# First attention layer of a vision tower on eight cores: two heads' score, maximum and mask products issued as pairs of 64-row products

## The chip, the cores and the metric

The kernel runs on the 8 cores of one Trainium2 chip. Each core works on its own two images, and no core waits for another. The time is the device time of one execution in microseconds, taken on the slowest core; the figure of a kernel is the median of several executions. The profile is one further execution with every instruction recorded, and its page and rows are those of the slowest core of that execution (core 5).

## The reference

16 images go through a patch embedding, an attention layer with 8 heads of 8 channels under a causal mask, a mixture of experts, an attention layer with 4 heads of 16 channels without a mask, and a slice attention. Each core has two images of 1024 tokens with 64 channels. The change touches the first attention layer alone:

```python
qkv = x @ w_qkv + b_qkv
q, k, v = jnp.split(qkv, 3, axis=-1)            # 8 heads of 8 channels each
att = jnp.einsum('bhqd,bhkd->bhqk', q, k) * (1.0 / math.sqrt(HD))
causal = jnp.tril(jnp.ones((Tq, Tq), dtype=bool))
att = jnp.where(causal[None, None], att, jnp.float32(-jnp.inf))
att = jax.nn.softmax(att, axis=-1)
y = jnp.einsum('bhqk,bhkd->bhqd', att, v)
return y.transpose(0, 2, 1, 3).reshape(Bq, Tq, Cq) @ w_proj + b_proj
```

Around it stand `h = h + attn(layernorm(h))` and the same for the other layers.

## The kernel before

**Stages.** The program has five phases for each of two images: embedding (t), first attention (a), mixture of experts (m), second attention (c), slice attention (s). In the orders, `a0` is the first attention of image 0 and `a1` that of image 1. Five tables of text (`SYNC_ORDER`, `GPSIMD_ORDER`, `SCALAR_ORDER`, `TENSOR_ORDER`, `VECTOR_ORDER`) name every step of every engine in the order in which that engine issues it. An engine works strictly through its own table and waits where a semaphore says so; there is no scheduler in the chip, and work of neighbouring phases is interleaved by the tables.

**Operands.** Queries and keys are split into three bf16 parts each, so that 6 x 8 rows of parts and 3 rows for the row maximum make 51 rows for a head, kept in a block of 64 partitions. Two heads stand above each other: `qs` holds the pair of heads in partitions 0 to 63 and 64 to 127. `ks` has a column block for each head, in which the other head's 64 partitions are zero. A product over all 128 partitions therefore gives the scores of one head.

**Units.** An image's attention is cut into 4 units of 4 heads (`GH = 4`) and 512 queries (`qh` 0 or 1): units 0 and 1 have the first 512 queries, units 2 and 3 the last 512. For each unit there are three kinds of work.

- `max.k.m`: the maximum of a row of scores. TensorE writes 128 queries x w keys into a PSUM bank (`maximum`, L607), VectorE reduces the bank to one column (L747). Where the block touches the diagonal, w is 128, 256, 384 or 512, and a second product adds the mask to the last 128 columns (L610: the identity is stationary and 128 columns of `mask` stream through it). Units 0 and 1 have 16 of these, all on the diagonal; units 2 and 3 have 32, of which 16 are full blocks of 512 without a mask. After the last one, VectorE forms the negated maxima and splits them in three (`part`, five short steps, L759 to L769), TensorE turns them (`rows`, L616), ScalarE copies them (L522), and SyncE sends them by DMA into `qs` (`rows`, L414). Only then can the scores of that unit begin.
- `score.g.j`: 128 keys x w queries, transposed (L655), with a mask product (L658) on the diagonal; ScalarE takes the exponential into `probs` (L538). A step g has four of them, one for each head.
- `prod.g`: four products of 32 output rows each with the values (L636, fp32), once all four exponentials of the step are there. At a unit's end `keep` (L530), `sec` (L724), the division, and at the image's end `yt` (L730) and `proj` (L737) follow.

**Banks.** PSUM has eight banks of 512 fp32 columns. Scores go through banks 0 to 2 in turn (`SCORES = 3`): score n waits for exponential n-3. Maxima go through banks 3 to 5 in turn (the first 28 through 4, 5 and 6): maximum n waits for reduce n-3. Bank 6 gathers the output, bank 7 (`misc`) serves everything short.

**DMA.** `stack` writes the parts to HBM, `fetch` (L404, L405) reads them back as `qs` and `ks`, `fill` (L439) writes the constant rows of `ks`. Half 0 of image 0 takes a way inside the chip (`expand`, L692).

The second attention phase uses the same functions with one head at a time (`PACK = 1`, 99 rows).

## Time and profile before

| | before |
|---|---|
| median of 3 runs | 446.81 us (446.0 to 454.85) |
| profiled execution, its own time | 446.36 us |
| its span on the slowest core | 444.5 us |
| spans of the 8 cores | 439.3 to 444.5 us |
| TensorE busy (matmul) | 426.2 us, 96% |
| VectorE busy | 325.4 us, 73% |
| ScalarE busy | 273.4 us, 62% |
| GpSimd busy | 117.4 us, 26% |
| maxima reduces L747 | 320, 177.2 us |
| exponentials L538 | 320, 150.2 us |
| maximum products L607, their masks L610 | 320 and 128 records, 100.6 and 27.3 us |
| score products L655, their masks L658 | 320 and 128 records, 95.6 and 25.7 us |

The span runs from the first to the last instruction; the profiled execution's own time is 1.9 us more. An instruction's duration holds its way through the engine, so that consecutive instructions overlap in the record: the spacing of their starts is what the engine gives, and "busy" counts the union. A maximum reduce of 512 columns lasts 684 ns in the record, and four in a row take 2.48 us.

The first attention layer begins with the first maximum product at 31.28 us and ends with the last `prod` of image 1 at about 178 us. The mixture of experts, the second attention and the slice attention fill the rest.

### The profile page before, as it was taken

What the parts mean: (1) busy time and instruction counts of PE and PEld (TensorE: products, weight loads), DVE (VectorE), ACT (ScalarE), POOL (GpSimd) and SP (SyncE); (2) the same over time, 40 slices, a digit from 0 to 9 for tenths busy, and PEclk for the clock granted to TensorE, in tenths of its full rate; (3) what the DMA queues carried; (4) which work ended last, traced back from release to release, by engine and by line L of the source; (5) the groups of instructions that cost most, each with busy time, mean ns of one, the idle gap of its engine ahead of it and who ended that gap; (6) DMA issues with size and microseconds to landing.
All of it is one profiled execution on the core that took longest, in us unless ns stands there. A gap on an engine that the chain in (4) does not pass through costs nothing.

```text
span 444.5 us, 7941 instructions; the slowest of 8 cores (439.3 to 444.5 us)
## 1 busy us (share of the span) xinstructions
PE 426.2 (96%) x2912; PEld 188.2 (42%) x2912; DVE 325.4 (73%) x734; ACT 273.4 (62%) x559; POOL 117.4 (26%) x111
## 2 busy tenths in 40 slices
PE   7899899999999999999999999999899999999996
PEld 4345444554465443334333332333325422354654
DVE  1577999798889833266837999999778962799831
ACT  1252455767668788676766534688745699856532
POOL 9115002540000200162666224610020000355500
PEclk9999899999999999999999999999989999999999
DMA  7913325453000000000013310033630000000011
GB/s 207 271 48 84 61 27 176 103 114 73 3 2 3 2 3 1 1 0 2 1 38 107 82 63 1 1 73 93 157 65 3 0 3 0 2 0 1 1 26 24
DMA packets 17848, 21.37 MB, mean 48 GB/s; under 512 B 7347, under 2 KB 15195, under 8 KB 17298
## 3 DMA queue, kind: packets, MB, share of 16 engines
q1 hardware_dynamic: 17378, 19.69, 17.9%
q0 software_dynamic: 432, 1.18, 1.0%
q8 instruction: 23, 0.38, 0.3%
q14 instruction: 15, 0.12, 0.1%
HBM read 14.69 MB, written 6.13 MB: 47 GB/s over the span
## 4 chain that ended last, share of the span: by engine, by line
PE 66%; DMA 10%; DVE 8%; SPq 6%; ACT 3%; issue 3%; POOL 3%; DVEq 0%; POOLq 0%; ACTq 0%
PE banks L636 13%; PE banks L655 12%; PE banks L607 11%; PE banks L1021 5%; DMA attn_ks<-attn_stack 4%; PE banks L970 3%; DVE attn_mxp L747 2%; SPq L465 2%; DMA tok_x<-tok_x_dram 2%; POOL moe_yt L906 2%; DMA attn_stack<-attn_parts 2%; PE banks L233 2%; PE banks L1462 2%; DMA attn_qs<-attn_mrows 2%; ACT attn_probs L538 1%
## 5 line engine op out<-in xcount | busy, mean ns | idle before, releaser
L747 DVE TENSOR_REDUCE attn_mxp<-banks 128x1 f32<-128x512 f32 (+3 forms) x320 | 177.2, 603 | 23.8 <-PE banks L607 12.6
L538 ACT ACTIVATE attn_probs<-banks 128x512 f32<-128x512 f32 (+3 forms) x320 | 150.2, 538 | 57.5 <-PE banks L636 24.9
L607 PE MATMUL banks<-attn_ks,attn_qs 99*128 99x512 bf16 (+4 forms) x320 | 100.6, 356 | 5.2 <-DMA attn_ks<-attn_stack 2.5
L655 PE MATMUL banks<-attn_qs,attn_ks 99*128 99x512 bf16 (+4 forms) x320 | 95.6, 349 | 1.6 <-DMA attn_qs<-attn_mrows 0.7
L636 PE MATMUL banks<-attn_probs,attn_v 128*32 128x512 f32 (+3 forms) x640 | 72.2, 543 | 0.0
L949 ACT ACTIVATE moe_hs<-banks,moe_b 128x512 f32<-128x512 f32 x64 | 41.9, 686 | 30.6 <-PE banks L1021 26.9
L607 PEld LDWEIGHTS banks<-attn_ks,attn_qs 128*128 128x128 bf16 (+1 forms) x320 | 30.1, 98 | 60.2 <-DVE attn_mxp L747 40.8
L906 POOL TENSOR_TENSOR moe_yt<-moe_yt,moe_yw 128x512 f32<-128x512 f32 x28 | 36.1, 1288 | 63.8 <-DVE moe_yw L1123 62.6
L655 PEld LDWEIGHTS banks<-attn_qs,attn_ks 128*128 128x128 bf16 (+1 forms) x320 | 29.5, 97 | 50.7 <-ACT attn_probs L538 32.6
L76 POOL TENSOR_TENSOR norm_stat<-norm_stat,norm_mhalf 128x4 f32<-128x4 f32 x16 | 16.7, 1045 | 108.6 <-DVE norm_stat L64 108.5
L1021 PE MATMUL banks<-norm_xt,moe_w1f 64*128 64x512 f32 x128 | 42.7, 641 | 0.4 <-ACT moe_hs L949 0.4
L970 PE MATMUL banks<-moe_hs,moe_w 128*64 128x512 f32 x128 | 33.5, 608 | 0.0
L1123 DVE TENSOR_TENSOR moe_yw<-banks,moe_ws 128x512 f32<-128x512 f32 x28 | 19.1, 685 | 12.8 <-ACT moe_ws L957 6.9
L610 PE MATMUL banks<-attn_mask,identb 128*128 128x128 bf16 x128 | 27.3, 225 | 0.0
L658 PE MATMUL banks<-attn_mask,identb 128*128 128x128 bf16 x128 | 25.7, 219 | 0.0
L636 PEld LDWEIGHTS banks<-attn_probs,attn_v 128*32 128x32 f32 x640 | 14.4, 108 | 25.9 <-issue 15.7
L1249 POOL TENSOR_TENSOR sl_wn<-sl_es,sl_rs 128x512 f32<-128x512 f32 x16 | 16.6, 1042 | 23.8 <-DVE sl_rs L1498 23.6
L957 ACT ACTIVATE moe_ws<-banks 128x512 f32<-128x512 f32 x32 | 19.0, 595 | 4.2 <-PE banks L1037 4.1
L1021 PEld LDWEIGHTS banks<-norm_xt,moe_w1f 64*128 64x128 f32 x128 | 12.2, 184 | 18.0 <-ACT moe_hs L949 12.9
L259 ACT ACTIVATE tok_ab<-banks 128x512 f32<-128x512 f32 x4 | 4.1, 1032 | 21.2 <-PE banks L233 21.2
L920 POOL TENSOR_TENSOR h<-h,moe_beta 128x512 f32<-128x512 f32 x2 | 2.5, 1272 | 51.6 <-DVE norm_xc L60 51.6
L233 PE MATMUL banks<-tok_x,tok_mw 128*64 128x512 f32 x64 | 14.6, 598 | 0.5 <-DMA tok_x<-tok_x_dram 0.5
(188 smaller groups left out, 539.5 us busy)
## 6 DMA issues: line engine op xcount, KB each, us to landing
tok_x<-tok_x_dram SPq DMA_DIRECT2D x4, 1088.0 KB, 9.9
attn_stack<-attn_parts SPq DMA_DIRECT2D x11, 192.0 KB, 2.8
attn_qs<-attn_stack SPq DMA_DIRECT2D x4, 396.0 KB
...
```

What stands on the lines that cost most here:

```text
L233: r = pe.matmul(halves[64 * k:64 * k + 64, vh].rearrange("p n v -> p (n v)"), mw[:, k, j, :], xs[b][:, vh, k:k + 16, j, :], start=(j == 0) ...
L538: act_e.activation(probs[:, GH * slot + j, 0:w], scores_t[:, n % SCORES, 0:w], ACT.Exp, scale=SCALE).then_inc(exp_done, 1)
L607: r = pe.matmul(out[:, 0:w], qs[b][0:K, qt // QT, hh // PACK, P * (qt % QT):P * (qt % QT) + P], ks[b][0:K, kh, hh, 0:w], start=True, stop= ...
L610: r = pe.matmul(out[:, w - P:w], identb[:], mask[:, 0, :], start=False, stop=True)
L636: r = pe.matmul(out_t[32 * j:32 * j + 32, q0 - 512 * qh:512], vv[b][:, kt, h0 + j, :], probs[:, GH * slot + j, 0:w], start=(kt == 0), stop ...
L655: r = pe.matmul(into, ks[b][0:K, kt // 4, h0 + j, P * (kt % 4):P * (kt % 4) + P], qs[b][0:K, qh, (h0 + j) // PACK, q0 - 512 * qh:512], sta ...
L658: r = pe.matmul(into[:, 0:P], identb[:], mask[:, 1, :], start=False, stop=True)
L747: dve.tensor_reduce(mxp[:, k % 4, j, qt % QT, kh:kh + 1], banks[:, plan.bank[n], 0:w], AX.X, ALU.max)\
L906: pool.tensor_tensor(yt[:, half, :], yt[:, half, :], yw[:, p % 2, :], ALU.add).then_inc(pair_added, 1)
L949: a.activation(hs[:, n % HS, :], banks[:, ZB[n % len(ZB)], :], ACT.Relu, bias=b1[:, s % E:s % E + 1])\
L970: r = pe.matmul(banks[64 * k:64 * k + 64, YB[n % len(YB)], :], w2[:, 2 * p % E + k, :], hs[:, (2 * n + k) % HS, :], start=True, stop=True, ...
L1021: r = pe.matmul(banks[:, ZB[n % len(ZB)], :], w1f[rows, e // 2, :], norm.xt[b][rows, 4 * half:4 * half + 4, :].rearrange("p t q -> p (t q) ...
```

## The change

In the first attention layer (`PACK = 2`) a step of `maximum` or `score` now covers two heads. It issues one product over partitions 0 to 63 and one over partitions 64 to 127, each into its own bank (`K = 64`). The zero blocks of `ks` are no longer read by these products. The mask is halved along its contraction as well: `identh` and `maskh` hold rows 0 to 63 and 64 to 127 as two parts, each present in both halves of the partitions, and `masked` adds part 0 to both heads and then part 1 to both heads. A diagonal pair therefore has 2 + 4 products, where two single steps had 2 + 2.

The bank arithmetic follows. A pair of maxima waits for the later of the two banks' previous users, and a pair of scores waits with `exp_done >= n + PACK - SCORES`, so the first of the pair (n even) waits for exponential n-2. The number of banks is unchanged. The reduces and the exponentials are the same as before, in number and in shape.

Two constants are loaded in the place of one (`identh` 64 KB and `maskh` 128 KB in the place of `mask` 64 KB).

All five tables are new for the whole program. The diff, cut to its core:

```diff
     def tensor(pe):
-        K = P if PACK == 2 else R
+        K = 64 if PACK == 2 else R
+        def masked(outs, which, sem):
+            for part in range(2):
+                for a, out in enumerate(outs):
+                    rows = slice(64 * a, 64 * a + 64)
+                    r = pe.matmul(out, identh[rows, part, :], maskh[rows, part, which, :], start=False, stop=part == 1)
+                    if part:
+                        r.then_inc(sem, 1)
         def maximum(k, m):
-            n = plan.before[k] + m
-            out, before = banks[:, plan.bank[n], :], plan.bank_before[n]
+            n = plan.before[k] + PACK * m
+            before = max((x for x in plan.bank_before[n:n + PACK] if x is not None), default=None)
...
-            r = pe.matmul(out[:, 0:w], qs[b][0:K, qt // QT, hh // PACK, P * (qt % QT):P * (qt % QT) + P],
-                          ks[b][0:K, kh, hh, 0:w], start=True, stop=not diag)
+            for a in range(PACK):
+                hh, rows = h0 + j + a, slice(64 * a, 64 * a + K)
+                last = pe.matmul(banks[:, plan.bank[n + a], 0:w], qs[b][rows, qt // QT, hh // PACK, P * (qt % QT):P * (qt % QT) + P],
+                                 ks[b][rows, kh, hh, 0:w], start=True, stop=not diag)
+                if not diag:
+                    last.then_inc(max_ready, 1)
             if diag:
-                r = pe.matmul(out[:, w - P:w], identb[:], mask[:, 0, :], start=False, stop=True)
-            r.then_inc(max_ready, 1)
+                masked([banks[:, plan.bank[n + a], w - P:w] for a in range(PACK)], 0, max_ready)
...
         def score(g, j):
-            if n >= SCORES:
-                pe.wait_ge(exp_done, n + 1 - SCORES)
+            if n + PACK > SCORES:
+                pe.wait_ge(exp_done, n + PACK - SCORES)
```

On TensorE, at the beginning of the last unit of image 1 (behind the output projection of image 0, L737 and L752), these rows stood before. L607 is a maximum product, L655 a score product with its mask L658, L616 the turned maxima, L636 a step's four products with the values.

```order
L737 MATMUL banks<-attn_wp,attn_yt 128x128 x4
L655 MATMUL banks<-attn_qs,attn_ks 128x384
L658 MATMUL banks<-attn_mask,identb 128x128
L607 MATMUL banks<-attn_ks,attn_qs 128x512
L655 MATMUL banks<-attn_qs,attn_ks 128x384
L658 MATMUL banks<-attn_mask,identb 128x128
L655 MATMUL banks<-attn_qs,attn_ks 128x256
L658 MATMUL banks<-attn_mask,identb 128x128
L607 MATMUL banks<-attn_ks,attn_qs 128x512
L616 MATMUL banks<-identb,attn_mparts 48x128
L636 MATMUL banks<-attn_probs,attn_v 32x512 x4
```

These rows stand there now. L619 is a pair of maximum products, L669 a pair of score products, L592 the four mask products of a pair, L649 the products with the values, L629 the turned maxima.

```order
L752 MATMUL banks<-attn_wp,attn_yt 128x128 x4
L669 MATMUL banks<-attn_qs,attn_ks 128x384 x2
L592 MATMUL banks<-attn_maskh,attn_identh 128x128 x4
L619 MATMUL banks<-attn_ks,attn_qs 128x512 x2
L649 MATMUL banks<-attn_probs,attn_v 32x512 x4
L669 MATMUL banks<-attn_qs,attn_ks 128x384 x2
L592 MATMUL banks<-attn_maskh,attn_identh 128x128 x4
L629 MATMUL banks<-identb,attn_mparts 48x128
L619 MATMUL banks<-attn_ks,attn_qs 128x512 x2
L669 MATMUL banks<-attn_qs,attn_ks 128x256 x2
L592 MATMUL banks<-attn_maskh,attn_identh 128x128 x4
```

Maximum pairs and score pairs now alternate nearly one to one, and a step with the values stands by itself between two pairs. From the first maximum of unit 1 of image 0 to the last maximum of image 1, `TENSOR_ORDER` changes between products of different array shape (128 rows x 128 columns, 64 x 128, 128 x 32, 128 x 48, 128 x 64) 54 times before and 104 times now. The 35 `prod` steps of that stretch stand in 23 groups before and in 33 now.

On SyncE, from the constants of the first attention to the first row maxima (L414 and L416: `rows`), these rows stood before. L439 is `fill`, L203 the input of image 1, L465 the key and query parts on their way to HBM, L404 and L405 `fetch`.

```order
L425 DMA identb<-attn_identb_dram 128x128
L425 DMA attn_mask<-attn_mask_dram 128x256
L439 DMA attn_ks<-attn_mfill_dram 3x4x512 x6
L203 DMA tok_x<-tok_x_dram 128x2176 x2
L465 DMA attn_stack<-attn_parts 64x3x512
L465 DMA attn_stack<-attn_parts 64x2x512
L465 DMA attn_stack<-attn_parts 64x512
L404 DMA attn_qs<-attn_stack 48x4x512
L405 DMA attn_ks<-attn_stack 48x4x512
L404 DMA attn_qs<-attn_stack 48x4x512
L405 DMA attn_ks<-attn_stack 48x4x512
L414 DMA attn_qs<-attn_mrows 3x8x128 x4
```

These rows stand there now.

```order
L427 DMA identb<-attn_identb_dram 128x128
L427 DMA attn_identh<-attn_identh_dram 128x256
L427 DMA attn_maskh<-attn_maskh_dram 128x512
L203 DMA tok_x<-tok_x_dram 128x2176 x2
L467 DMA attn_stack<-attn_parts 64x3x512
L467 DMA attn_stack<-attn_parts 64x2x512
L467 DMA attn_stack<-attn_parts 64x512
L416 DMA attn_qs<-attn_mrows 3x8x128 x2
L406 DMA attn_qs<-attn_stack 48x4x512
L407 DMA attn_ks<-attn_stack 48x4x512
L406 DMA attn_qs<-attn_stack 48x4x512
L407 DMA attn_ks<-attn_stack 48x4x512
```

The first row maxima go ahead of `fetch`, and `fill` (now L441, x6) goes behind it.

## Rows read from the trace of the kernel before

**Rows 1.** Spans and granted clock: the profiled core and the other die.

```profile
core 5: 444.5 us, clock 0.992
die 0 (median of its cores): 440.8 us, clock 0.996
```

**Rows 2.** Busy time by stretch; units 1 to 7 of maxima, then what follows.

```profile
core 5: us, PE busy (x) PEld busy (x) DVE busy (x) ACT busy (x) POOL busy (x), PEclk, DMA share, GB/s
46.50:53.70 7.20, 6.62 (x43) 3.46 (x42) 6.88 (x18) 2.96 (x7) 0.00 (x0) 0.76 0.30 50
53.70:71.00 17.30, 17.02 (x141) 7.71 (x140) 17.30 (x44) 8.83 (x24) 0.15 (x1) 1.00 0.36 80
71.00:94.00 23.00, 22.28 (x170) 11.35 (x167) 19.62 (x47) 15.96 (x36) 13.44 (x15) 1.00 0.54 124
94.00:101.60 7.60, 7.60 (x88) 4.93 (x87) 7.13 (x21) 5.03 (x15) 0.00 (x0) 1.00 0.33 82
101.60:110.60 9.00, 9.00 (x71) 4.19 (x69) 7.44 (x23) 7.40 (x15) 0.00 (x0) 1.00 0.38 66
110.60:131.00 20.40, 20.40 (x188) 11.05 (x188) 17.99 (x44) 13.26 (x36) 0.00 (x0) 1.00 0.01 2
131.00:153.80 22.80, 22.80 (x199) 12.02 (x191) 19.80 (x47) 18.65 (x42) 2.31 (x2) 1.00 0.01 2
153.80:178.10 24.30, 23.92 (x246) 10.04 (x245) 9.41 (x43) 19.99 (x50) 1.01 (x1) 1.00 0.01 2
```

**Rows 3.** Groups by line and shape, 46.5 to 153.8 us: count, busy us, mean ns, idle.

```profile
L747 DVE TENSOR_REDUCE attn_mxp<-banks 128x1 f32<-128x512 f32 x92 | 58.2, 684 | 4.5 <-PE banks L607 3.1 <-PE banks L610 1.3
L538 ACT ACTIVATE attn_probs<-banks 128x512 f32<-128x512 f32 x76 | 40.8, 601 | 15.0 <-PE banks L658 7.5 <-PE banks L636 3.7 <-PE banks L655 3.6
L607 PE MATMUL banks<-attn_ks,attn_qs 128*128 128x512 bf16 x92 | 32.4, 381 | 0.3 <-DVE attn_mxp L747 0.2
...
L607 PEld LDWEIGHTS banks<-attn_ks,attn_qs 128*128 128x128 bf16 x173 | 16.8, 98 | 19.8 <-DVE attn_mxp L747 12.2 <-issue 0.2
...
L747 DVE TENSOR_REDUCE attn_mxp<-banks 128x1 f32<-128x384 f32 x28 | 14.3, 549 | 2.5 <-PE banks L610 2.5
...
L747 DVE TENSOR_REDUCE attn_mxp<-banks 128x1 f32<-128x256 f32 x28 | 10.4, 418 | 2.6 <-PE banks L610 2.4
...
L747 DVE TENSOR_REDUCE attn_mxp<-banks 128x1 f32<-128x128 f32 x28 | 7.2, 285 | 1.4 <-PE banks L610 1.0
...
L538 ACT ACTIVATE attn_probs<-banks 128x128 f32<-128x128 f32 x24 | 5.6, 276 | 3.5 <-PE banks L636 1.8 <-PE banks L658 1.5
```

**Rows 4.** Timeline of the first maxima: start us, us, engine, line, shape, count, idle.

```profile
31.28 0.22 PE L607 MATMUL banks<-attn_ks,attn_qs 128*128 128x128 bf16 x1
...
31.33 0.22 PE L610 MATMUL banks<-attn_mask,identb 128*128 128x128 bf16 x1
...
31.59 2.01 DVE L747 TENSOR_REDUCE attn_mxp<-banks 128x1 f32<-128x128 f32 x7 [0.48 <-PE banks L610]
31.94 0.10 PEld L607 LDWEIGHTS banks<-attn_ks,attn_qs 128*128 128x128 bf16 x1 [0.34 <-DVE attn_mxp L747]
```

**Rows 5.** Timeline around the last maximum, 151.4 to 153.8 us.

```profile
151.36 2.48 DVE L747 TENSOR_REDUCE attn_mxp<-banks 128x1 f32<-128x512 f32 x4
...
153.64 0.22 PE L658 MATMUL banks<-attn_mask,identb 128*128 128x128 bf16 x1
153.78 1.92 PE L636 MATMUL banks<-attn_probs,attn_v 128*32 128x512 f32 x16
```

**Rows 6.** TensorE timeline: three score products of 512 columns in a row.

```profile
161.43 0.82 PE L655 MATMUL banks<-attn_qs,attn_ks 128*128 128x512 bf16 x3
```

**Rows 7.** TensorE timeline in the experts: 64-row products, upper and lower half in turn.

```profile
199.99 1.13 PE L1021 MATMUL banks<-norm_xt,moe_w1f 64*128 64x512 f32 x4
```

**Rows 8.** TensorE timeline: an unpaired fp32 product of 128 rows and 256 columns.

```profile
22.78 1.08 PE L676 MATMUL banks<-attn_xt,attn_wqk 128*128 128x256 f32 x4
```

**Rows 9.** The page's group of the experts' first products.

```profile
L1021 PE MATMUL banks<-norm_xt,moe_w1f 64*128 64x512 f32 x128 | 42.7, 641 | 0.4 <-ACT moe_hs L949 0.4
```

More of the change, by code:

```diff
@@ L388, in attention_phase @@
     if item == 0:
-        loads += [(identb, "identb"), (mask, "mask")]
+        loads += [(identb, "identb"), (identh, "identh"), (maskh, "maskh")]
     NFIRST, NCONST = 16 * len(first), 16 * len(loads)
@@ L651, in score @@
                 pe.wait_ge(mrow_loaded, 16 * PACK * (k + 1))
-            if n >= SCORES:
-                pe.wait_ge(exp_done, n + 1 - SCORES)
-            into = scores_t[:, n % SCORES, 0:w]
-            r = pe.matmul(into, ks[b][0:K, kt // 4, h0 + j, P * (kt % 4):P * (kt % 4) + P],
-                          qs[b][0:K, qh, (h0 + j) // PACK, q0 - 512 * qh:512], start=True, stop=not diag)
+            if n + PACK > SCORES:
+                pe.wait_ge(exp_done, n + PACK - SCORES)
+            for a in range(PACK):
+                hh, rows = h0 + PACK * j + a, slice(64 * a, 64 * a + K)
+                last = pe.matmul(scores_t[:, (n + a) % SCORES, 0:w], ks[b][rows, kt // 4, hh, P * (kt % 4):P * (kt % 4) + P],
+                                 qs[b][rows, qh, hh // PACK, q0 - 512 * qh:512], start=True, stop=not diag)
+                if not diag:
+                    last.then_inc(st_ready, 1)
             if diag:
-                r = pe.matmul(into[:, 0:P], identb[:], mask[:, 1, :], start=False, stop=True)
-            r.then_inc(st_ready, 1)
+                masked([scores_t[:, (n + a) % SCORES, 0:P] for a in range(PACK)], 1, st_ready)
         def step(what, b, arg):
@@ L708, in step @@
                         pe.wait_ge(*earlier)
-                if plan.before[k] + m == plan.early:
+                if plan.before[k] + PACK * m == plan.early:
                     for done in max_free:
@@ L1724 @@
+s0.turn.5 s0.spread.3 s0.turn.6 s0.means s1.logits.3-4 s0.turn.7 s0.qk s0.v_out s0.scores s1.turn.0 s1.spread.0
+s1.turn.1 s1.logits.5 s0.turn_p s1.turn.2 s0.outputs s1.logits.6-7 s1.turn.3 s1.spread.1 s0.spread_out s1.spread.2
+s1.turn.4 s0.add_h.0-1 s1.spread.3 s1.turn.5 s1.eps s1.means s1.turn.6 s1.qk s1.v_out s1.scores s1.turn_p s1.turn.7
+s1.outputs s1.spread_out s1.add_h.0-1
 """
 VECTOR_ORDER = """
-t0.load a0.consts t0.join.0 a0.ln.0.0-1 a0.ln.0.3-4 a0.scale.0 t0.join.1 a0.ln.1.0-1 a0.ln.1.3-4 a0.parts.0.0-2
@@ L1762 @@
-s1.less.0 s0.sum.7 s0.inverse.7 s1.top.1 s1.sum.0 s1.less.1 s1.top.2 s1.inverse.0 s1.less.2 s1.sum.1 s0.means
-s1.inverse.1 s0.centres s1.sum.2 s1.top.3 s1.inverse.2 s1.less.3 s0.scores s1.top.4 s1.sum.3 s1.less.4 s1.top.5
-s1.inverse.3 s1.less.5 s1.sum.4 s0.outputs s1.inverse.4 s1.sum.5 s1.top.6 s1.inverse.5 s1.less.6 s1.top.7 s1.less.7
-s1.sum.6 s1.inverse.6 s1.sum.7 s1.inverse.7 s0.add_h.0-1 s1.means s1.centres s1.scores s1.outputs s1.add_h.0-1
+a0.consts t0.load t0.join.0 a0.ln.0.0-1 a0.ln.0.3-4 a0.scale.0 t0.join.1 a0.ln.1.0-1 a0.ln.1.3 a0.parts.0.0-1
@@ new lines @@
+c0.divide.0 c1.max.0.29-31 c1.max.1.0-1 c1.part.0.0-3 s0.fold_x c1.max.1.2 c1.part.0.4 c1.max.1.3-8 s0.fold_v
+c1.max.1.9-12 c0.sec.1 c0.divide.1 c1.max.1.13-31 c1.part.1.0 c0.proj c1.part.1.1-4 s0.ln.0.0-1 s0.ln.1.0-1
+s0.ln.0.3-4 s0.scale.0 s0.fold_qk s0.top.0 s0.ln.1.3 s0.less.0 s0.top.1 s0.ln.1.4 c1.sec.0 c1.divide.0 s0.less.1
+s0.sum.0 s0.scale.1 s0.top.2 s0.inverse.0 s0.sum.1 s0.less.2 s0.top.3 s0.inverse.1 s0.less.3 s0.sum.2 s0.inverse.2
+c1.sec.1 c1.divide.1 s0.sum.3 s0.inverse.3 s0.top.4 s0.less.4 s0.top.5 c1.proj s1.ln.1.0 s1.ln.0.0 s1.ln.1.1 s1.ln.0.1
@@ L1766 @@
+s0.add_h.0-1 s1.means s1.centres s1.scores s1.outputs s1.add_h.0-1
 """
@@ L1835, in vit_tower_kernel @@
             attn[n] = sb("attn_" + n, shape)
-        for n, shape in (("parts", [P, 3, T]), ("mparts", [P, 48]), ("mrows", [48, P]), ("mask", [P, 2, P])):
+        for n, shape in (("parts", [P, 3, T]), ("mparts", [P, 48]), ("mrows", [48, P]), ("identh", [P, 2, P]),
+                         ("maskh", [P, 2, 2, P])):
             attn[n] = sb("attn_" + n, shape, BF16)
@@ L1912, in _rows, with _halves @@
     return np.broadcast_to(v, (n, v.shape[0]))
+def _halves(x):
+    halves = x.reshape((2, 64) + x.shape[1:]).swapaxes(0, 1)
+    return np.concatenate([halves, halves], 0)
 def _twice_on_diagonal(w):
```

305 lines of the change are left out of this document (147 added, 158 removed).

## The prediction, made before the changed kernel ran

> **What bounds the kernel now.** The cores differ little and the clock is nearly full [rows 1], so core 5 speaks for all. I read the busy time by stretch first, one stretch for each unit of maxima [rows 2]. From 46.5 to 153.8 us, 107.3 us in all, TensorE is recorded busy nearly throughout, but a matmul's record holds its way through the array: three score products of 512 columns take 0.82 us together although one lasts 0.38 [rows 3, 6], so a new one starts every 0.22 us. VectorE is the second candidate. Its busy times in the seven stretches add up to 96.2 us of 107.3 [rows 2].
>
> What VectorE needs: four reduces of 512 columns take 2.48 us, one lasts 0.684, so they start every 0.60 us and each hides 0.085 of its length behind the next [rows 3, 5]. With the same overlap the others start every 0.46 (384 columns), 0.33 (256) and 0.20 (128) [rows 3]. By their counts: 92 x 0.60 + 28 x (0.46 + 0.33 + 0.20) = 83 us. The union of the seven stretches less the maxima (58.2 + 14.3 + 10.4 + 7.2 = 90.1 us, overlaps among them counted twice) leaves some 7 us for the rest (parts, layer norm, divisions). So VectorE needs about 90 of 107 us.
>
> What TensorE needs: a column costs 0.22/512 us, or 0.43 ns [rows 6]. Maximum products: 92 x 512 + 28 x 768 = 68,600 columns, 29 us. Scores, nearly as many, 24 us (about 57,000 columns by the counts of their exponentials). The 35 steps with the values are dear: two of 512 columns take 1.92 us, less 0.17 for the last one's way out, so 0.88 each [rows 5]. Masks, values and the rest fill up to nearly the stretch. TensorE's array is idle for about a tenth of it. TensorE and VectorE are thus bound together: in unit 2 VectorE shows 17.30 of 17.30 us, in units 3 and 7 TensorE holds it back (19.62 of 23.00, 19.80 of 22.80) [rows 2].
>
> **What the change does, part by part.**
>
> *The products side by side.* Does a pair cost one? The experts' first product already works on 64 rows, upper and lower half in turn. Four records of 512 columns take 1.13 us, while four unpaired fp32 records of 256 columns, all 128 rows, take 1.08 [rows 7, 8]. Twice the columns in the same time: the halves run side by side. The group says the same: 128 records of 0.641 us would be 82 us in a row, and they fill 42.7 [rows 9]. I take the full halving: 29/2 + 24/2 = 26.5 us of TensorE between 46.5 and 153.8 us. The masks give nothing: two parts for a pair, side by side, cost what two whole ones cost.
>
> *What that is worth.* Only what VectorE can take. If it ran without a gap, the stretch would shrink from 107 to about 90 + 3 for the dependent steps of the parts. That is the upper bound of the gain, 14 us.
>
> *The banks.* Three banks in turn, now in twos. A pair starts when the first reduce of the pair before has ended, and then only one reduce is left as cover. The round trip: reduce ends at 31.59 + 0.285 = 31.88, the weight load starts at 31.94 (0.06), the product with it. A main product of 128 columns is followed by its mask 0.055 later, which lasts 0.22 and ends at 31.55, and VectorE starts at 31.59 (0.04) [rows 4]. For a diagonal pair there are two mask parts. So from the end of a reduce to the start of the next pair's: 0.05 + w/2.4 ns per column + 0.055 + 0.22 + 0.04 us, that is 0.42, 0.47, 0.52 and 0.58 us for 128, 256, 384 and 512 columns, and 0.05 + 0.38 + 0.04 = 0.47 for a full block of 512 without a mask. A pair's cycle is a reduce's length plus this, or two spacings where that is more:
>
> - 128: 0.285 + 0.42 = 0.70 (two spacings: 0.40)
> - 256: 0.418 + 0.47 = 0.89 (0.66)
> - 384: 0.549 + 0.52 = 1.07 (0.93)
> - 512 with a mask: 0.684 + 0.58 = 1.26 (1.20)
> - 512 without: 1.15, so 1.20 (1.20)
>
> A unit of the first 512 queries then takes 2 x (0.70 + 0.89 + 1.07 + 1.26) = 7.8 us, one of the last 512 takes 7.8 + 8 x 1.20 = 17.4. Units 1 to 7 are three of the first and four of the second kind: 93 us with nothing in the way. The exponentials have the same shape of cycle: 0.276 + 0.42 = 0.70 for 128 columns, 0.601 + 0.47 = 1.07 for a full block, 1.18 with a mask [rows 3].
>
> *Alternating in one queue.* TensorE takes pairs of maxima and of scores nearly in turn, and waits for VectorE and ScalarE by turns. Where a narrow pair of maxima (0.70) stands between wide pairs of scores (1.07 to 1.18), the loop takes the longer. I went through the new order unit by unit, taking for each loop the longer of the two cycles: units 1 to 7 come to 8.2, 17.7, 19.9, 8.4, 8.3, 19.9 and 19.4 us, together 101.8. Against the stretches of before (7.2, 17.3, 23.0, 7.6, 9.0, 20.4, 22.8) [rows 2] the narrow units lose about 1 each and units 3 and 7 gain 3 each.
>
> *VectorE's other work,* 7 us, falls half into gaps of these loops and half ahead of a reduce: 3.5 us.
>
> *The steps with the values.* A step of 512 columns holds TensorE for 0.88 us [rows 5]; if it stands behind a pair of maxima and a pair of scores (0.33 each), the next pair comes after 1.54 us and not 1.26. Before, two more products were already under way. On top comes the change of shape. A 128-column product starts at 153.64, the next of the same shape would start 0.055 later, but the step of other shape starts at 153.78: 0.09 us lost [rows 5]. The orders change shape 54 times before and 104 times now in this stretch, 50 x 0.09 = 4.5 us of TensorE. TensorE's free time takes most of both: 17 steps of 512 columns, about half late by 0.2 to 0.3, and a third of the shape changes: 3.5 us.
>
> By the Trainium skill (TensorEngine Tiling (Array Packing), Key Properties) changing the tiling mode, not just the tile, drains TensorE. The row above agrees with 0.09 us for each. By the rule alone the sum would stand as it does, with all 4.5 us at risk.
>
> *The beginning.* Up to the first maximum nothing moves but constants under cover. `fetch` now waits behind the first row maxima, and `fill` behind `fetch`. Both must land before unit 2, at 53.7 us [rows 2]; I expect some 2 us to spare and cost it at 0. If late, unit 2 starts late by as much.
>
> *The tail,* 24.3 us from the last reduce to the experts [rows 2]: ScalarE is busy 20.0 of it. Pair cycles instead of 0.49 us an exponential, but less TensorE: 23 pairs come to 22.4 us and 1.4 for the rest, 23.8. Gain 0.5. Later stages have the same instructions in a slightly different order: 0, give or take 1.5.
>
> **The sum.** Units 1 to 7: 101.8 + 3.5 + 3.5 = 108.8 against 107.3, so +1.5. Tail -0.5. 446.4 + 1.0 = 447.4 for the profiled execution's own time, and the median of the runs is 0.4 above it. **447 us**: 26 us of TensorE's work go and the time stays.
>
> **Rivals.**
>
> *TensorE was the bound (faster).* For it: it has no idle time in units 4 to 7, and weight loads of maximum products wait for VectorE only 12.2 us in all [rows 2, 3]. If pairs flow and the order keeps the narrow pairs off the wide ones, units 3, 5, 6 and 7 fall to VectorE's need: 107 to about 97, 437 us. It decides if VectorE's start-to-start in these units is under 1.05 of its spacing. Against it: the round trips above.
>
> *Waits in turn (slower).* The same single queue, but every step of the values and change of shape falls on the path: the 8 us that I count at 3.5, all of VectorE's 7 us, and the granted clock. Before unit 1, TensorE paused and the clock fell for part of the stretch, to 0.76 in the mean [rows 2]; there a product costs twice. With TensorE a third idle more such falls are possible, about 1 us each. 107 to 117 or more, 457 us. It decides if a pair's cycle of 512 columns is above 1.4 us in the mean.
>
> *The pairs don't run side by side in bf16.* Then the second mask part costs on top: 256 products of 0.055, 14 us of TensorE, and 460. Rows 7 speak against it [rows 7].
>
> The Trainium skill (TensorEngine Tiling (Array Packing), Gotcha 1: PSUM Pressure) says that different row tiles cannot write the same PSUM bank at once. Each of a pair has its own bank here, so this is not in the sum.
>
> **How the numbers follow.** The forecast has 0.70, the faster rival 0.14, the two slower ones 0.14 and 0.02. The forecast's own range is 441 to 453: each of the three allowances (other work, values, late stages) may be 0 or double. To leave out no more than 2 in 10, the range reaches to the rivals' near sides: 438 to 456. Within 2% (about what a measurement can tell from no change) is 438 to 456 as well, so 0.14 faster, 0.70 same, 0.16 slower.
>
> **What would show it.** In the changed profile: products of a pair starting within 0.01 us of each other; the reduces of 128 columns with gaps before them, now waiting for the mask product L592, and in units 1, 2 and 4 longer stretches than before; units 3 and 7 shorter by 2 to 4 us; TensorE's weight loads waiting for VectorE and ScalarE far more than 12 us; shape changes of 0.09 us. I am wrong if the seven units together leave 103 to 114 us, or if the experts, the second attention and the slice attention together move by over 2 us.

## The result, and the profile after

| | median us | runs |
|---|---|---|
| before | 446.4 | 4 (445.3 to 454.85) |
| after | 453.5 | 4 (451.9 to 456.1) |
| ratio | 1.017 | 95% interval 1.014 to 1.020 |

The forecast was 447, range 438 to 456. The time lies inside it, 6.5 us above the forecast: the change makes the kernel slower by 1.7%. Some executions of either kernel have a few or all cores at a mean clock near 0.93 and take some per cent longer; every span and length below comes from cores whose mean clock was above 0.95, unless it is said otherwise.

The cores of the profiled execution (span and mean granted clock; before in [rows 1]):

```profile
core 6: 450.1 us, clock 0.970
core 7: 446.9 us, clock 0.985
die 0 (median of its cores): 448.4 us, clock 0.980
die 1 (median of its cores): 448.3 us, clock 0.981
```

Every core's clock is lower than before. Busy time by stretch on core 6, units 1 to 7 and then the tail; this answers to [rows 2]:

```profile
core 6: us, PE busy (x) PEld busy (x) DVE busy (x) ACT busy (x) POOL busy (x), PEclk, DMA share, GB/s
48.70:60.40 11.70, 8.41 (x66) 3.19 (x68) 8.68 (x23) 2.56 (x5) 1.03 (x1) 0.51 0.36 74
60.40:82.70 22.30, 18.45 (x183) 8.14 (x179) 19.39 (x47) 10.33 (x27) 0.00 (x0) 0.72 0.01 2
82.70:104.70 22.00, 19.68 (x196) 8.31 (x198) 18.23 (x38) 15.77 (x34) 12.66 (x14) 1.00 0.43 82
104.70:113.10 8.40, 7.26 (x110) 3.31 (x105) 7.57 (x22) 5.01 (x15) 0.00 (x0) 1.00 0.49 127
113.10:122.60 9.50, 8.23 (x85) 2.91 (x85) 7.97 (x25) 6.35 (x13) 0.00 (x0) 1.00 0.91 223
122.60:142.80 20.20, 18.22 (x246) 8.07 (x248) 17.93 (x40) 14.43 (x39) 0.00 (x0) 1.00 0.09 24
142.80:164.90 22.10, 20.25 (x227) 8.17 (x227) 20.20 (x48) 18.11 (x41) 0.00 (x0) 1.00 0.01 3
164.90:190.30 25.40, 21.25 (x271) 8.71 (x265) 9.06 (x42) 20.64 (x50) 2.04 (x2) 1.00 0.01 2
```

TensorE now has idle time in every stretch. Units 3 to 7 end up as long as before. Units 1 and 2 are longer, and their clock column reads 0.51 and 0.72. Core 6 is the worst. For the table, the time at which each part begins (for a unit its first reduce) is taken as the median over the eight cores, and a length is the difference of two such times, so that the lengths of a row add up. A short gap between units 0 and 1 counts with unit 0. The median of the cores' own lengths differs a little: 16.6 for unit 0 after, 7.2 and 11.6 for unit 1 before and after, and 107.5 and 104.0 for the experts.

| us | first reduce at | unit 0 | unit 1 | unit 2 | units 3 to 7 | tail | experts | span |
|---|---|---|---|---|---|---|---|---|
| before | 31.1 | 15.0 | 7.3 | 17.3 | 82.2 | 24.2 | 107.7 | 441.7 |
| after | 32.0 | 17.0 | 11.4 | 19.8 | 81.9 | 25.4 | 104.1 | 448.4 |

(Experts: from the first of their first products to the last of their second ones.) So the beginning gives +0.9, unit 0 +2.0, unit 1 +4.1, unit 2 +2.5, units 3 to 7 nothing, the tail +1.2 and the experts -3.6; behind them nothing moves.

**The clock.** The stretches of core 6 around units 1 and 2, cut where the granted clock changes:

```profile
48.90:52.30 3.40, 2.36 (x26) 1.29 (x28) 2.79 (x10) 0.19 (x1) 0.00 (x0) 0.50 0.49 124
52.30:55.70 3.40, 2.10 (x20) 0.96 (x18) 2.50 (x7) 2.17 (x4) 0.00 (x0) 0.50 0.72 123
55.70:59.10 3.40, 2.65 (x20) 0.65 (x16) 2.84 (x7) 0.00 (x0) 1.03 (x1) 0.50 0.03 8
59.10:62.50 3.40, 2.92 (x20) 0.92 (x16) 2.35 (x6) 1.38 (x4) 0.00 (x0) 0.50 0.00 0
62.50:65.90 3.40, 3.38 (x24) 1.12 (x24) 2.43 (x7) 1.33 (x4) 0.00 (x0) 0.50 0.02 5
65.90:69.30 3.40, 2.10 (x25) 0.96 (x27) 3.40 (x8) 1.69 (x7) 0.00 (x0) 1.00 0.01 2
69.30:76.20 6.90, 6.38 (x60) 3.27 (x52) 5.64 (x15) 3.15 (x6) 0.00 (x0) 0.51 0.01 2
```

The same core before:

```profile
44.00:48.50 4.50, 2.45 (x17) 0.97 (x14) 4.34 (x13) 2.01 (x4) 0.00 (x0) 1.00 0.82 152
48.50:51.90 3.40, 3.18 (x18) 1.92 (x18) 3.28 (x10) 0.00 (x0) 0.00 (x0) 0.50 0.31 36
51.90:55.00 3.10, 3.10 (x25) 1.69 (x22) 2.93 (x6) 2.83 (x7) 0.00 (x0) 1.00 0.00 0
```

Both kernels pause ahead of unit 1 and fall from 2.4 to 1.2 GHz. Before, TensorE is then recorded busy for 3.18 of 3.40 us and the clock is back after that stretch. After, it is busy for 2.36, 2.10, 2.65, 2.92 and 3.38 of 3.40 us in the five stretches of a fall that lasts 17 us, gets 3.4 us at the full clock with 2.10 busy, and falls for 6.8 more. No core of before had over 3.4 us at half clock there. After, every core had 14 to 24 us of it between 34 and 77 us, in one to three pieces.

TensorE's timeline in unit 0 (start us, us, ... idle before), where pairs run at the full clock:

```profile
32.51 0.23 PE L619 MATMUL banks<-attn_ks,attn_qs 64*128 64x128 bf16 x2
32.58 0.28 PE L592 MATMUL banks<-attn_maskh,attn_identh 64*128 64x128 bf16 x4
33.24 0.23 PE L619 MATMUL banks<-attn_ks,attn_qs 64*128 64x128 bf16 x2 [0.38 <-DVE attn_mxp L762]
...
33.96 0.28 PE L619 MATMUL banks<-attn_ks,attn_qs 64*128 64x256 bf16 x2 [0.38 <-DVE attn_mxp L762]
...
34.87 0.28 PE L619 MATMUL banks<-attn_ks,attn_qs 64*128 64x256 bf16 x2 [0.52 <-DVE attn_mxp L762]
...
35.78 0.34 PE L619 MATMUL banks<-attn_ks,attn_qs 64*128 64x384 bf16 x2 [0.51 <-DVE attn_mxp L762]
...
36.88 0.34 PE L619 MATMUL banks<-attn_ks,attn_qs 64*128 64x384 bf16 x2 [0.65 <-DVE attn_mxp L762]
```

Two products of 128 columns take 0.23 together where one takes 0.22 [rows 4]: the pairs run side by side. The cycles are 0.72 (128 columns), 0.91 (256) and 1.10 (384) against 0.70, 0.89 and 1.07 worked out. In unit 1 the same products at half clock:

```profile
49.92 0.40 PE L619 MATMUL banks<-attn_ks,attn_qs 64*128 64x256 bf16 x2 [0.38 <-DVE attn_mxp L762]
50.11 0.42 PE L592 MATMUL banks<-attn_maskh,attn_identh 64*128 64x128 bf16 x4
51.05 0.40 PE L619 MATMUL banks<-attn_ks,attn_qs 64*128 64x256 bf16 x2 [0.52 <-DVE attn_mxp L762]
```

The 256-column cycle is 1.13 and not 0.91: the pair's products take 0.40 instead of 0.28 and its masks 0.42 instead of 0.28 (unit 0: `34.08 0.28` for the same masks), and both lie between one reduce and the next.

Groups by line and shape, units 1 to 7 on core 6 (compare [rows 3]):

```profile
L762 DVE TENSOR_REDUCE attn_mxp<-banks 128x1 f32<-128x512 f32 x92 | 58.7, 683 | 5.9 <-PE banks L619 3.5 <-PE banks L592 1.8
...
L619 PE MATMUL banks<-attn_ks,attn_qs 64*128 64x512 bf16 x92 | 19.3, 416 | 6.1 <-DVE attn_mxp L762 6.0
...
L619 PEld LDWEIGHTS banks<-attn_ks,attn_qs 64*128 64x128 bf16 x174 | 8.6, 94 | 36.0 <-DVE attn_mxp L762 34.1 <-issue 1.4
```

The maximum products of 512 columns fill 19.3 us instead of 32.4, and their weight loads wait 34.1 us for VectorE instead of 12.2. VectorE's own work is as long as it was.

### The profile page after: what moved, and what is told of

Same layout as the page of the kernel before. It is cut to its first block, busy times and chain, and to the rows that moved or that the text cites. A ratio compares the mean times of both kernels' runs of the same rounds, so it can differ in the third digit from the quotient of the medians.

```text
span 450.1 us, 8456 instructions; the slowest of 8 cores (446.6 to 450.1 us)
## 1 busy us (share of the span) xinstructions
PE 413.0 (92%) x3168; PEld 170.9 (38%) x3168; DVE 328.0 (73%) x734; ACT 274.0 (61%) x559; POOL 117.8 (26%) x111
## 3 DMA queue, kind: packets, MB, share of 16 engines
q1 hardware_dynamic: 17522, 19.82, 17.3%
## 4 chain that ended last, share of the span: by engine, by line
PE 70%; DVE 10%; ACT 7%; DMA 5%; issue 3%; POOL 3%; SPq 2%; ACTq 0%; POOLq 0%; DVEq 0%
PE banks L649 12%; PE banks L619 10%; PE banks L669 9%; DVE attn_mxp L762 7%; PE banks L1036 7%; PE banks L985 5%; ACT attn_probs L540 3%; PE banks L233 3%; PE banks L592 2%; PE banks L1497 2%; DMA tok_x<-tok_x_dram 2%; PE banks L1052 2%; PE banks L1477 2%; PE banks L1379 2%; PE banks L1364 2%
## 5 line engine op out<-in xcount | busy, mean ns | idle before, releaser
L762 DVE TENSOR_REDUCE attn_mxp<-banks 128x1 f32<-128x512 f32 (+3 forms) x320 | 179.3, 603 | 25.7 <-PE banks L592 13.3
L619 PE MATMUL banks<-attn_ks,attn_qs 99*128 99x512 bf16 (+4 forms) x320 | 77.3, 367 | 14.7 <-DVE attn_mxp L762 12.9
L669 PE MATMUL banks<-attn_qs,attn_ks 99*128 99x512 bf16 (+4 forms) x320 | 74.4, 361 | 8.9 <-ACT attn_probs L540 7.0
L649 PE MATMUL banks<-attn_probs,attn_v 128*32 128x512 f32 (+3 forms) x640 | 75.5, 553 | 0.0
L76 POOL TENSOR_TENSOR norm_stat<-norm_stat,norm_mhalf 128x4 f32<-128x4 f32 x16 | 16.7, 1047 | 194.1 <-DVE norm_stat L64 194.1
L964 ACT ACTIVATE moe_hs<-banks,moe_b 128x512 f32<-128x512 f32 x64 | 41.6, 684 | 26.2 <-PE banks L1036 25.1
L619 PEld LDWEIGHTS banks<-attn_ks,attn_qs 64*128 64x128 bf16 (+1 forms) x320 | 21.1, 96 | 74.0 <-DVE attn_mxp L762 62.9
L669 PEld LDWEIGHTS banks<-attn_qs,attn_ks 64*128 64x128 bf16 (+1 forms) x320 | 20.6, 96 | 60.4 <-ACT attn_probs L540 47.5
L1036 PE MATMUL banks<-norm_xt,moe_w1f 64*128 64x512 f32 x128 | 39.5, 641 | 0.0
L592 PE MATMUL banks<-attn_maskh,attn_identh 64*128 64x128 bf16 x512 | 37.7, 230 | 0.0
L592 PEld LDWEIGHTS banks<-attn_maskh,attn_identh 64*128 64x128 bf16 x512 | 25.4, 101 | 9.3 <-issue 3.1
L649 PEld LDWEIGHTS banks<-attn_probs,attn_v 128*32 128x32 f32 x640 | 13.5, 109 | 20.5 <-issue 10.1
L1264 POOL TENSOR_TENSOR sl_wn<-sl_es,sl_rs 128x512 f32<-128x512 f32 x16 | 16.6, 1043 | 17.4 <-DVE sl_rs L1513 17.4
L1036 PEld LDWEIGHTS banks<-norm_xt,moe_w1f 64*128 64x128 f32 x128 | 11.4, 184 | 16.7 <-ACT moe_hs L964 11.8
L1303 ACT ACTIVATE sl_wt<-banks 128x512 f32<-128x512 f32 x16 | 9.5, 592 | 9.7 <-PE banks L1379 9.3
```

The lines of the kernel that those rows point to most:

```text
L592: r = pe.matmul(out, identh[rows, part, :], maskh[rows, part, which, :], start=False, stop=part == 1)
L619: last = pe.matmul(banks[:, plan.bank[n + a], 0:w], qs[b][rows, qt // QT, hh // PACK, P * (qt % QT):P * (qt % QT) + P], ks[b][rows, kh, hh ...
L649: r = pe.matmul(out_t[32 * j:32 * j + 32, q0 - 512 * qh:512], vv[b][:, kt, h0 + j, :], probs[:, GH * slot + j, 0:w], start=(kt == 0), stop ...
L669: last = pe.matmul(scores_t[:, (n + a) % SCORES, 0:w], ks[b][rows, kt // 4, hh, P * (kt % 4):P * (kt % 4) + P], qs[b][rows, qh, hh // PACK ...
L762: dve.tensor_reduce(mxp[:, k % 4, j, qt % QT, kh:kh + 1], banks[:, plan.bank[n], 0:w], AX.X, ALU.max)\
L964: a.activation(hs[:, n % HS, :], banks[:, ZB[n % len(ZB)], :], ACT.Relu, bias=b1[:, s % E:s % E + 1])\
```

## The experiments

A span below is the median over all cores of a run's executions whose mean clock was above 0.95, with their number in brackets. The runs stand in three sets, each on its own chip. Before is 441.4 (42 cores), 441.8 (42) and 441.6 (52) beside the three sets, and after 448.6 (32) and 449.4 (10).

**Half the height, apart from waits and orders.** After's orders and waits in twos, but full products:

```
-        K = 64 if PACK == 2 else R
+        K = P if PACK == 2 else R
-                hh, rows = h0 + j + a, slice(64 * a, 64 * a + K)
+                hh, rows = h0 + j + a, slice(0, K)
```

(scores alike; one mask product of full height for each head).

> The orders and the waits in twos of the changed kernel, but each head's product again over all 128 rows with one mask product, one head after the other, so TensorE has its 26 us back in units 1 to 7. If the slow stretch of units 1 and 2 comes from a clock that falls because TensorE is relieved, the clock stays up there: units 1 and 2 (median of the cores: 11.4 and 19.8 us in the changed kernel) fall to about 9 and 18, while units 3 to 7 (81.9 us) rise by 5 or more because each pair now takes twice as long on TensorE: 451 to 458 us. If the new orders and waits alone make units 1 and 2 slow, these stay at 11 and 20 and the time goes to 458 us or more.

Measured: ratio to before 1.028 [1.024, 1.032], span 455.4 (34 cores); the two executions at full clock took 459.5 and 460.1. Units 3 to 7 last 89.5, the tail 27.7, unit 1 10.7, unit 2 19.4. The clock is down for 7 us at most, and this splits unit 1: on cores 0 and 5, where it did not fall at all, it takes 9.2 and 9.0, on the four cores with a fall of 6.8 us 10.9. Unit 2, in which the clock is up on every core, takes 19.4 on all of them, so what it lost against before's 17.3 is not the clock. The pairs' work does count: with these waits and orders it gives back 7.6 us in units 3 to 7 and 2.3 in the tail.

**The old orders.** Pairs as in after, with before's five tables, a pair standing where its second head stood:

```
-VECTOR_ORDER = after's   (and the four others)
+VECTOR_ORDER = before's
```

> The changed kernel's paired products with the orders of before; on TensorE a pair stands where its second head stood. Theory (the 3.6 us that the experts' stretch gained come from the new orders): that stretch (median of the cores 107.7 before, 104.1 changed) is back at 107 to 108, and with fewer changes of shape but coarser waits the attention is no faster: 455 to 460 us. Rival (the orders are what costs): the attention's stretch falls towards the 146 us of before and the whole is at 446 us or under.

Measured: ratio 1.055 [1.044, 1.066], span 467.2 (40). The falls of the clock are the longest here: 10 to 37 us in all between 34 and 87 us. Units 3 to 7 last 93.3 on cores at full clock there, and the experts 107.5: their gain in after is gone, so it comes from the orders.

**The waits alone.** The kernel before, one edit, full products, old orders:

```
+            if PACK == 2:
+                later = [x for x in plan.bank_before[n:n + 2] if x is not None]
+                before = max(later, default=None) if m % 2 == 0 else None
             if before is not None:
                 pe.wait_ge(max_done, before + 1)
```

> The kernel before with one edit: in the first image's attention every second maxima product waits for both its own bank and the next one's, and the other does not wait. The work of TensorE is unchanged, so the clock should stay high. If waiting in twos is cheap when the loops hide it, units 3 to 7 stay within 2 us of 82.2, and only unit 1 gains 1 to 2 (7.3 to 8 or 9); time 446 to 450, ratio 1.00 to 1.008. If waiting in twos is the main price when TensorE has full-height products, 2 x 0.3 us of work comes behind each wait: some 64 waits x 0.1 us, 7 us more, 453.

The edit holds for both images, and for the maxima alone: the scores keep their own waits. Measured: 459.9 (20) against 441.8; the one execution at full clock took 465.2 beside 447.7. Both expectations were too low: 18 us. On core 6:

```profile
47.60:57.00 9.40, 6.94 (x42) 3.39 (x43) 7.10 (x18) 2.85 (x6) 0.00 (x0) 0.82 0.01 1
57.00:76.50 19.50, 17.09 (x137) 7.73 (x139) 18.15 (x44) 8.89 (x22) 0.10 (x1) 1.00 0.34 108
...
143.80:169.40 25.60, 23.65 (x195) 11.46 (x188) 20.18 (x47) 19.13 (x42) 2.32 (x2) 1.00 0.01 2
```

TensorE and VectorE both have idle time in a stretch that grew: they now take turns. The clock did not stay high either, though TensorE's work is that of before. Of the two cores at full clock elsewhere, core 6 fell for 3.4 us and core 7 for 10.2:

```profile
49.70:53.10 3.40, 2.70 (x14) 1.16 (x12) 2.53 (x6) 0.00 (x0) 0.00 (x0) 0.50 0.00 0
53.10:56.50 3.40, 2.66 (x12) 1.11 (x10) 1.81 (x3) 0.99 (x2) 0.00 (x0) 0.50 0.00 0
56.50:59.90 3.40, 3.40 (x15) 1.53 (x14) 2.25 (x4) 2.09 (x5) 0.00 (x0) 0.50 0.00 0
```

Unit 1 takes 9.4 on core 6 and 11.3 on core 7. A fall three times as long as before's thus needs no lighter work; the waits in twos suffice. Units 3 to 7 at the full clock, side by side:

| units 3 to 7, us | old orders | new orders |
|---|---|---|
| full products, each bank waited for alone | 82.2 (before) | not tried |
| full products, waits in twos | 92.9 (maxima only) | 89.5 |
| pairs of half height, waits in twos | 93.3 | 81.9 (after) |

The waits in twos for the maxima alone cost 10.7. Under the old orders the pairs win none of it back, and the new orders with full products are only 3.4 under it. Both together win all of it. The left cell of the middle row is not quite like the others, which have the score products wait in twos as well; what that costs by itself was not tried, so 3.4 and "none" are lower bounds.

**Narrow pairs one head after the other.** After, but a pair of up to 256 columns gives each head its own wait, product and masks:

```
+            apart = PACK == 2 and w <= 256
+            if apart:
+                before = plan.bank_before[n]
...
+                if apart and a and plan.bank_before[n + a] is not None:
+                    pe.wait_ge(max_done, plan.bank_before[n + a] + 1)
```

> The changed kernel, but in pairs of 128 and 256 columns each head waits for its own bank and has its product and masks by itself; wider pairs as changed. Theory (the round trip of a pair with three banks limits the narrow pairs): a cycle of two narrow reduces falls from 0.72 and 0.91 us to 0.45 and 0.7, unit 0 from 11.3 towards 10, units 4 and 5 by 0.5 each: 3 to 5 us in all, 449 to 451 us, and TensorE, busier, may keep its clock in unit 1. Rival (round trips are hidden elsewhere): no change beyond 1 us, 453.

The edit holds for narrow pairs of scores as well. Measured: ratio 1.011 [1.007, 1.016], span 446.8 (34). Unit 0 lasts 15.0 on the cores whose clock did not fall in it, nearly as in before, and 16.6 on the two where it did. Unit 1 keeps its 11.1 and its half clock. By itself this does not clear the narrow pairs' waits there, as the low clock could hide them; the run of both edits below does.

**Work for the clock.** Products of zeros into a spare bank, that nothing reads, ahead of some of the maxima's waits in units 0 to 2:

```
+            if PACK == 2 and b == 0:
+                extra = {0: (0, 0, 0, 2, 2, 2, 0, 2), 1: (4, 2, 2, 2, 2, 2, 2, 2),
+                         2: (1, 1, 1, 1, 1, 0, 1, 1, 1, 1) + (0,) * 6, 3: (0,) * 16}[k][m]
+                if extra:
+                    misc.take(pe)
+                for _ in range(extra):
+                    pe.matmul(misc.bank, norm.zeros[0:64, 0:P], norm.zeros[0:64, :], start=True, stop=True)
```

> The changed kernel with added products of zeros (64 rows, 512 columns, into the short bank, nothing reads them) ahead of the waits of the maximum pairs of image 0's units 0, 1 and 2. Theory (the low clock costs time): the granted clock stays at 1.0 through units 0 to 2; unit 1 goes from 11.4 to about 9, unit 2 from 19.8 to about 18, the whole to about 449 us. Rival (the waits in twos cost it, the clock is a bystander): the clock stays up and the units stay at 11 and 20, or get longer by the added products: 453 us or more.

> The kernel after with 64-row products of zeros (512 columns, into the spare bank) ahead of some of the maxima's waits in units 0 to 2; nothing reads them. Clock theory: the half clock in units 1 and 2 costs 5 to 6 us, so where the granted clock stays at 2.4 GHz unit 1 lasts 9.1 instead of 11.4, unit 2 19.3 instead of 19.8, and the median over three rounds is 447 to 450, ratio 1.000 to 1.008. Rival, waits for two banks alone: unit 1 stays at 11 and the time at 453. Rival, the added products delay the maxima's own: slower than 454.

> The zero products ahead of maxima in units 0 to 2 for a third time, beside the changed kernel itself. On the cores whose clock did not fall elsewhere the span was 443 to 446 against 447 to 450. Clock theory: 4 to 5 us less than the kernel after on the median core, unit 1 at 9.1 where the granted clock is 1.00. Rival, the gain belonged to the disturbed chips of the earlier executions: 453 as after.

Measured: 445.7 (26), 446.0 (30) and 445.6 (30), in all three some 3 to 4 under after. Whole-kernel medians were 465.8, 467.0 and 466.9, with the clock of some cores at 0.93 in every execution, so the times forecast for the whole kernel can't be read. Core 6 of the second one, units 1 to 3:

```profile
48.80:57.90 9.10, 7.97 (x85) 3.34 (x83) 8.40 (x22) 2.17 (x4) 1.03 (x1) 1.00 0.58 97
57.90:77.20 19.30, 15.49 (x189) 7.04 (x186) 18.82 (x46) 10.17 (x27) 0.00 (x0) 1.00 0.01 2
77.20:98.20 21.00, 19.64 (x197) 8.29 (x199) 18.29 (x39) 15.85 (x35) 11.95 (x13) 1.00 0.36 77
```

The clock stays at 2.4 GHz, and with more work in the same queue unit 1 takes 9.1 instead of 11.4 and unit 2 19.3 instead of 19.8. Over the three executions with a trace this held on 10 of the 14 cores that were at full clock elsewhere; on all 8 cores of after the clock fell. On core 1 of the same execution it still fell, and unit 1 took 11.1:

```profile
48.10:51.50 3.40, 3.40 (x23) 1.74 (x21) 1.60 (x7) 0.42 (x1) 0.00 (x0) 0.50 0.45 111
51.50:54.90 3.40, 3.40 (x28) 2.01 (x25) 1.64 (x5) 0.88 (x2) 0.00 (x0) 0.51 0.88 132
```

TensorE is recorded busy throughout and the fall lasted 6.8 us all the same, so a high recorded share does not by itself make a fall short. The zero products are not free either: unit 0 takes 16.9 with them where the clock holds, and 15.8 in after. The gain of 3 to 4 us is what is left.

**Both.** The two edits above in one kernel:

```
+ the edit of the narrow pairs
+ the zero products
```

> Both edits together: the zero products of the run before, and the pairs of up to 256 columns one head after the other, each with its own wait for a bank. If the clock and the wait for two banks are separate costs, their gains add up: 2 us from the waits (mostly in unit 0 and its gap, 17.0 to 15.1) and 4 to 5 from the clock, 446 to 448 median, ratio 0.998 to 1.004. If the zero products fill the idle time in which the single waits gained, no more than the zero products alone, 448 to 450. What neither touches, unit 3 to 7, stays at 82.

Measured: 445.1 (34); one execution without cores at 0.93 took 449.4. That is 0.9 less than the zero products alone in the same set, and the narrow pairs alone gave 1.8: the gains overlap in part. Unit 1 with its clock held takes 9.0 against 9.1 with the zero products alone, so the waits for narrow pairs cost it next to nothing.

**The beginning.** Three places of the orders put back:

```
-a0.consts t0.load t0.join.0 ... a0.ln.1.3 a0.parts.0.0-1 a0.ln.1.4 a0.parts.0.2 a0.scale.1
+t0.load a0.consts t0.join.0 ... a0.ln.1.3-4 a0.parts.0.0-2 a0.scale.1
-a0.parts.1.0-1 a0.bias a0.parts.1.2 a0.stack.1
+a0.parts.1.0-2 a0.stack.1 a0.bias
```

> The kernel after with three places of the orders put back as in before: on VectorE t0.load ahead of a0.consts and a0.ln.1.4 ahead of a0.parts.0, on GpSimd a0.bias behind the first image's parts and stack. If the later first max (31.1 to 32.0) comes from ln.1.4 standing behind the parts, the first max comes at 31.1 again and the whole program shifts by 0.9: 452 to 453, ratio 1.012 to 1.018. If it comes from the loads (two tables where there was one) or from an early clock fall, the first max stays at 32.0 and nothing moves.

Measured: 448.4 (20) beside after's 449.4 (10), but the traces, all cores of which were at 0.92 to 0.93, show the first reduce at 33.9 against 33.8 for the kernel after in that set. GpSimd's step L76 does come earlier, at 26.8 against 28.0 us at the median, and the first reduce does not follow. The span speaks for the order and the first reduce against it: open.

The kernel after itself, beside it:

> The changed kernel itself once more, as the ground for the runs beside it: 452 to 455, ratio 1.013 to 1.020, median first max 32.0, unit 1 11.4, unit 2 19.8, experts 104.

Measured: 449.4 (10). The executions with all cores at 0.91 to 0.94 took 466.3 and 466.8, and before's in that set 467.5 to 469.4, so the loss of 1.7% is one of the full clock and was not seen at the lower one. Whole-kernel ratios of this set are to be read beside that: the beginning put back has 0.996 [0.993, 1.000] to before, the zero products 0.998 [0.994, 1.001].

**The late orders alone.** Before's kernel and orders until each engine's last step of the first attention layer (of both images, though the expectations name only the first), then the remaining steps in after's order:

```
 SYNC_, GPSIMD_, SCALAR_, VECTOR_, TENSOR_ORDER:
-before's steps
+before's steps up to the last of a0 and a1, then after's without those already done
```

> The kernel before, with full 128-row products and its own orders until the last step of the first image's attention on each engine, and after's orders for all that follows. If after's 3.6 us gain in the experts (107.7 to 104.1) comes from the new orders of the later stages, this keeps it without the pairs' price: units and tail as before (last max at 153, experts' first product at 177), experts 104 to 105, time 442 to 444, ratio 0.990 to 0.995. If the gain came only because the experts began 10 us later (other work, loads and tables long done), the experts stay at 107 to 108 and the time at 446 to 447.

> Before's kernel with after's orders from the end of the first image's attention on, a second time, for an interval: 442 to 445 median, ratio 0.990 to 0.995, experts 104.5 on each core against 107.7. If the first execution's gain was the chip's, the ratio comes out at 1.00.

Measured: spans 438.8 (34) and 437.6 (10), 3 and 4 under before; executions at full clock 442.8 and 445.2 beside before's 447.7; and 0.991 [0.986, 0.995] in the second set, where both kernels' cores were at 0.93. Experts: 104.6 on core 6, with the first reduce (31.1) and the end of the last (152.6) where before has them at the median (31.1, 152.9). This is the fastest version. The page's group of the experts' first products, in after:

```profile
L1036 PE MATMUL banks<-norm_xt,moe_w1f 64*128 64x512 f32 x128 | 39.5, 641 | 0.0
```

The same 128 records with the same mean of 641 ns fill 39.5 us, where before they fill 42.7 [rows 9]; in the spliced kernel they fill 39.5 too. TensorE's timeline of that kernel shows how (core 7):

```profile
182.25 1.13 PE L1021 MATMUL banks<-norm_xt,moe_w1f 64*128 64x512 f32 x4
...
241.54 1.12 PE L1021 MATMUL banks<-norm_xt,moe_w1f 64*128 64x512 f32 x2
```

Two `first` steps next to each other, an even and an odd one, use the upper and the lower half and take 1.13 us together. One alone takes 1.12. Before's order has eight of its 64 `first` steps alone (`m0.first.10`, `m0.first.17`, `m1.first.0` ...), after's has two (`m1.first.12`, `m1.first.19`). Three pairs more save 3 x 1.1 = 3.3 us, nearly all of the 3.6 (some pairs take up to 1.7 us, where the second step waits, in both kernels). That the gain comes with the orders of the later stages is shown by the splice; that it is these pairs is worked out from the traces, as no run changed them alone.

## Why the prediction came out as it did

- *What bounds the kernel, and the products side by side:* held. The products of a pair start 0.003 us apart and two take 0.23 where one took 0.22. The 26 us remain an estimate; measured is that the maximum products of 512 columns fill 13.1 us less.
- *The banks:* held. The cycles measured are 0.02 to 0.03 above those worked out. Where pairs of 512 columns follow each other freely, VectorE takes them without a gap, as its timeline in unit 7 shows (four reduces in 2.54 us, five in 3.16), but between the two groups it waits 0.58 us for TensorE:

```profile
146.35 2.54 DVE L762 TENSOR_REDUCE attn_mxp<-banks 128x1 f32<-128x512 f32 x4
149.46 3.16 DVE L762 TENSOR_REDUCE attn_mxp<-banks 128x1 f32<-128x512 f32 x5 [0.58 <-PE banks L619]
```

- *Alternating in one queue, with VectorE's other work and the values:* held as a sum for units 3 to 7. They were put at 75.9 plus most of the 7 us of allowances, and last 81.9. That each allowance was right by itself was not shown. Unit by unit the pattern was another: units 3 and 7 were to be 2 to 4 us shorter and are 0.4 and 0.8 shorter at the median (22.3 to 21.9, 22.9 to 22.1), and unit 5, put at 8.3, takes 9.5. The 0.09 us for a change of shape came true in the place looked at: a product of 512 columns makes way for the next of its shape after 0.22, and in unit 7 for a step with the values after 0.31 (starts at 145.32 and 145.63). Underneath, more moved than the text said: 10.7 us lost to the waits, won back by lighter products and new orders together.
- *Units 1 and 2:* the term that was mis-sized. Unit 1 was put at 8.2 and unit 2 at 17.7, with the clock named only in a rival, as "about 1 us each". Measured 11.4 and 19.8. With the clock held, unit 1 is 9.1: 2.3 us of its 4.1 are the clock. The other 1.8 stay when the clock holds, with full products too (9.0 and 9.2); every kernel that shows them waits in twos, and no run with the clock held has these waits alone. Unit 2 is 19.3 with the clock held, so the clock has 0.5 of its 2.5 at the median, and the working, at 17.7, was low by more than that. What failed is taking the length of before's fall (3.4 us) as that of any fall: after was at half clock for 14 to 24 us. Lighter work is one cause: with full products under the same orders and waits it is at most 6.8. It is not the only one: with full products and old orders the waits in twos alone make it up to 10.2 on a core at full clock elsewhere.
- *Unit 0 and the beginning:* costed at 0, measured +2.0 and +0.9. Unit 0 has only maxima, narrow pairs above all, and the working's own cycles of 0.70 for 128 columns against 0.40 for two spacings applied there too; the sum began at unit 1. On cores whose clock held, it takes 15.8, and 15.0 with separate waits. On cores 0 to 3 the clock fell for 3.4 to 6.8 us from 34 to 38 us on, and it takes 17.4 to 18.6. Of the 0.9, about 0.7 shows on cores whose clock did not fall near 11 us (31.0 to 31.7 at the median); three cores had such a fall instead of two. The late a0.ln.1.4 puts GpSimd's step L76 from 25.1 to 26.6 us on these cores, but putting it back did not bring the first reduce forward, and with before's own orders and the pairs' two tables it also comes at 32.0. The cause remains open.
- *`fetch` and `fill`:* held. The last `fetch` was issued by 51.4 us and the last `fill` by 53.5, the DMA engines were nearly idle from 55.7 us on (8 GB/s), and unit 2's first reduce came at 60.4.
- *The tail:* put at -0.5, measured +1.2. The pair waits cost more than the saved TensorE work gave: with separate waits for narrow pairs 24.9, with full products 27.7.
- *Later stages, 0 ± 1.5:* wrong, -3.6, and by the text's own condition (a move of over 2 us) it failed. Its other condition, 103 to 114 us for the seven units, is met at the median (113.1) but not on the profiled core 6 (116.2). The rows were at hand: [rows 7] shows four records in 1.13 us, used only to prove that pairs share the array, while the orders already showed six `first` steps less alone.
- *The rivals:* waits in turn was the nearer one. Its part on the clock came true, larger than it said, and the experts' gain hid 3.6 us of it. The sign that it named, a mean pair cycle of 512 columns above 1.4 us, decides nothing: it is 1.41 in units 3 to 7 of after and 1.53 in before. TensorE as the bound and pairs not side by side are out for the kernel after.

That the time fell inside the range is in part luck: the gain in the experts, put at 0, took off 3.6 of the 9.4 us that the rest went beyond the sum. Without it the time would have been 457.1, outside the range. By its own last step (447.4, and the median 0.4 above) the sum comes to 447.8, where the forecast says 447. The forecast was 1.0 above before, the result 7.1. Units 1 to 7 grew by 6.3 at the median (106.8 to 113.1) and not by 1.5, unit 0 and the beginning by 2.9 and not 0, the tail is 1.7 above its term, and the experts take 3.6 off: 4.8 + 2.9 + 1.7 - 3.6 = 5.8 of the 6.1.
